# Moving convolution taps, gates, outputs and head projections between the half-loops in which cross attention starts

## The chip, the cores and the metric

One core of a Trainium2 chip runs the whole program. The metric is device time in microseconds (us), the median of several executions. The engines are PE (TensorE, matmuls and transposes), ACT (ScalarE, activations), DVE (VectorE), POOL (GpSimd) and SP (SyncE, which issues the loads). Each engine runs its own instruction stream in order and waits for the others by semaphores.

## The reference, cut to what matters

A pre-norm decoder of six sublayers on x, 4 batches of 256 rows by 128 columns. The first two matter here:

```python
x = x + _L0_attn_ref(_layernorm(x), ...)                 # state-space layer ("mamba"): in_proj, causal conv of 4 taps,
                                                         # silu, decays exp(segsum), Y = (C B^T * L) (x dt), y * silu(z), RMS norm, out_proj
x = x + _L0_xattn_ref(ctx_1024, _layernorm(x), mask, ...)# cross attention, 8 heads of 64
#   kv_input = concat([layer_norm(ctx), layer_norm(latents)])   512 keys per batch, queries are the 256 latents
#   q, k = l2norm(q) * q_scale, l2norm(k) * k_scale ; sim = q k^T * 8 ; out = softmax(sim) v ; layer_norm(out @ Wo)
```

The queries and half of the keys and values of a batch come from x after the first sublayer, so a batch's cross attention can start once that batch's first sublayer has ended. The other half of keys and values come from the context alone.

## The kernel before, in words

All of the first two sublayers is cut into steps, and one list, `ORDER`, gives the steps in the order in which every engine takes its own share of each. A step has a name and two numbers: `("sim", b, h)` is the score products of heads h and h+1 of batch b. The main part of the list is a loop over n, the half-loops: n = 8b + h. At every even n stands sim(b, h); then what the table `FIRST` has for n; then, at every even n from 4 on, `den` or `pv` of the sim steps four half-loops back; then what the table `LAST` has for n; then, from n = 8 on, the finishing steps of the batch before. The change rewrites these two tables and nothing else.

The steps, with what each engine does in them:

- in(g, c), g = 1 for batches 2 and 3 ("second pair"): input projection of channel group c. For c of 2 to 5 PE multiplies (L569), ACT applies the first tap and bias (L1051), DVE adds three more taps (L1328, L1330). silu(1, c) (L1056) and in(1, 0), in(1, 1), the gates z (L1059), need ACT's silu table, and exp_table (L1044) brings the exp table back.
- front b (PE L599 to L611, DVE L1349 to L1363), grow b (ACT exp, L1077), decay b (DVE L1368), back b (PE L618, L619; DVE L1374, L1378; ACT square L1082): the chain of the first sublayer for batch b, in this order.
- out b and gain b: output projection (PE L627, L631), mean square (DVE L1382), its root on POOL (L1685), the residual and the statistics of x (DVE L1388, L1225 to L1228), their root on POOL (L1690, L1691). rows2 b: the normalised rows (DVE L1234). latent b: PE transposes them (L638), DVE scales them (L1409).
- head(s, tile): keys or queries of 128 rows, s = 0 context keys, 1 latent keys, 2 queries; PE L496, DVE copy L1265 (s above 0), ACT square L993 and for s = 0 copy L995. sum: DVE L1271. root: POOL L1667, L1669, L1670. norm: DVE L1286 scales the queries. turn: PE transposes (L511), ACT copies (L969). value: PE L484, ACT L978.
- sim: PE L651, ACT 8 exponentials L1096. den: PE denominators L663 and half of the value products L521, DVE reciprocal L1417 and share L1279. pv: the other half. result b: output projection L674, DVE statistics L1426 to L1429, L1432, a root on POOL, L1439, then the next statistics. rows3, turn3, gates, cell belong to the third sublayer.

PE writes to eight banks: four are emptied by ACT, four by DVE. In each set a bank is used again only when the use four before it has been emptied. POOL takes its roots in the order of the list as well: those of head sums, of out and gain, and of result.

SP issues the next layers' weights once the statistics of all four batches (gain 3) are there.

Of the kernel before, what the change touches and what calls it, by code (L numbers as in the profile page):

```python
# [92 lines left out]
def decoder(nc, io):  # L93
    ctx = ExitStack()
    with ctx:
# [213 lines left out]
        def each(step, s, b):  # L309

            return [(step, s, 2 * b), (step, s, 2 * b + 1)]
# [8 lines left out]
        ORDER += each("head", 2, 0) + each("sum", 2, 0) + each("root", 2, 0) + each("head", 1, 0) + [("norm", 2, 0)] + each("sum", 1, 0) + [("norm", 2, 1)]  # L320
        ORDER += each("root", 1, 0) + [("value", 0, c) for c in (5, 6, 7)] + [("front", 1, 0)] + each("turn", 2, 0) + each("turn", 1, 0)

        FIRST = {0: [("grow", 1, 0), ("decay", 1, 0)], 2: [("out", 1, 0), ("gain", 1, 0)], 3: [("latent", 1, 0)], 4: [("back", 2, 0)], 6: [("rows2", 2, 0)],
                 8: [("latent", 2, 0)], 10: [("out", 3, 0), ("gain", 3, 0)], 16: [("latent", 3, 0)]}
        LAST = {0: [("in", 1, 3), ("back", 1, 0)] + each("head", 0, 1) + [("in", 1, 4)], 1: [("in", 1, 5)] + each("value", 1, 0),
                2: [("rows2", 1, 0)] + [("silu", 1, c) for c in (2, 3, 4, 5)] + [("in", 1, 0), ("in", 1, 1), ("exp_table", 1, 0)] + each("turn", 0, 1) + each("sum", 0, 1) + [("front", 2, 0), ("grow", 2, 0)],
                3: each("head", 2, 1) + [("decay", 2, 0)] + each("sum", 2, 1) + each("root", 2, 1),
                4: each("head", 1, 1) + each("norm", 2, 1), 5: [("out", 2, 0)] + each("turn", 1, 1) + [("gain", 2, 0)] + each("turn", 2, 1),
                6: [("front", 3, 0)] + each("sum", 1, 1) + each("root", 0, 1) + each("root", 1, 1) + each("value", 1, 1),
                7: [("grow", 3, 0)] + each("head", 0, 2) + [("decay", 3, 0)],  # L330
                8: each("turn", 0, 2) + each("sum", 0, 2) + each("head", 2, 2), 9: each("sum", 2, 2) + each("root", 2, 2) + [("back", 3, 0)],
                10: each("head", 1, 2) + each("norm", 2, 2), 11: each("turn", 2, 2) + each("turn", 1, 2) + each("sum", 1, 2),
                12: [("rows2", 3, 0)] + each("root", 0, 2) + each("value", 1, 2), 13: each("root", 1, 2) + [("halves", 0, 0)],
                14: each("head", 0, 3), 15: each("turn", 0, 3) + each("sum", 0, 3),
                16: each("head", 2, 3), 17: each("sum", 2, 3) + each("root", 2, 3), 18: each("head", 1, 3) + each("norm", 2, 3),
                19: each("turn", 2, 3) + each("turn", 1, 3) + each("sum", 1, 3), 20: each("root", 0, 3) + each("value", 1, 3), 21: each("root", 1, 3)}
        for n in range(B * XH + 9):
            b, h = n // XH, n % XH
            if n < B * XH and h % 2 == 0:
                ORDER.append(("sim", b, h))  # L340
            ORDER += FIRST.get(n, [])
            if h % 2 == 0 and 0 <= n - 4 < B * XH:
                ORDER.append((("den", "pv")[h // 2 % 2], (n - 4) // XH, (n - 4) % XH // 4))
            ORDER += LAST.get(n, [])

# [1388 lines left out]
def program(nc, arrays):  # L1734

    io = {}
    for name, a in arrays.items():
        io[name] = nc.dram_tensor("in_" + name, a.shape, mybir.dt.from_np(a.dtype), kind="ExternalInput").ap()
    for name in ("x", "ctx"):
        io[name] = io[name].rearrange("b (h p) d -> p (b h) d", p=P)  # L1740
    out = nc.dram_tensor("out_rows", (B, S, D), F32, kind="ExternalOutput").ap()
    io["out"] = out.rearrange("b (h p) d -> p (b h) d", p=P)
    decoder(nc, io)
# [98 lines left out]
```

## Time and profile before

| | us |
|---|---|
| median of 3 runs | 426.37 |
| the 3 runs | 422.38, 426.37, 426.50 |
| the profiled execution's own time | 424.38 |
| its span in the trace | 422.6 |

| engine | busy us | share of the span |
|---|---|---|
| PE | 363.4 | 86% |
| DVE | 252.8 | 60% |
| ACT | 223.4 | 53% |
| POOL | 86.8 | 21% |

The chain that ended last is PE for 66% of the span, DVE for 16%, ACT for 11%. The part that the change touches runs from about 55 us (first sim) to about 153 us (sim(2, 0), from which on the order is the same). A busy PE is not always a fast PE: the clock that it was granted is 1.0 (2.4 GHz) or 0.5 (1.2 GHz), and the rows below that give it say which.

### The profile page before, as it was taken

How to read it: one execution, taken by the hardware profiler on the slowest of the kernel's cores; microseconds unless marked ns; L12 is line 12 of the kernel's file. 1: busy time of each engine (PE TensorE's matmuls, PEld its weight loads, DVE VectorE, ACT ScalarE, POOL GpSimd, SP SyncE). 2: the span in 40 equal slices, each digit the busy share in tenths (PEclk: the TensorE clock that was granted, in tenths of full speed). 3: DMA queues.
4: the chain of work that ended last, by engine and by line, in shares of the span. 5: the costliest groups of instructions: out<-in, count | busy, mean ns of one | idle time of the engine just before them, and what ended most of it. 6: DMA issues, size and time to landing. Idle time of an engine off the chain costs nothing.

```text
span 422.6 us, 8336 instructions
## 1 busy us (share of the span) xinstructions
PE 363.4 (86%) x3250; PEld 225.9 (53%) x3250; DVE 252.8 (60%) x659; ACT 223.4 (53%) x417; POOL 86.8 (21%) x127
## 2 busy tenths in 40 slices
PE   2678959779898999899989798898878788799997
PEld 1365435546566555656666545444445554347637
DVE  4986755766675645623543575847783455677361
ACT  2676575965746685675606452587654333333220
POOL 3210830114622623170101120200200030010000
PEclk9969997989999999999999996999987889898999
DMA  8400000000004000000013000000000000000000
GB/s 258 173 1 2 1 2 0 0 2 2 0 2 134 23 2 0 2 2 2 2 20 150 0 2 2 2 2 3 3 2 3 2 0 0 0 2 0 26 0 25
DMA packets 4949, 8.99 MB, mean 21 GB/s; under 512 B 432, under 2 KB 3632, under 8 KB 4656
## 3 DMA queue, kind: packets, MB, share of 16 engines
q1 hardware_dynamic: 4912, 8.48, 6.0%
q8 instruction: 26, 0.43, 0.4%
q14 instruction: 11, 0.09, 0.1%
HBM read 7.95 MB, written 0.52 MB: 20 GB/s over the span
## 4 chain that ended last, share of the span: by engine, by line
PE 66%; DVE 16%; ACT 11%; issue 4%; DMA 2%; SPq 0%; POOL 0%; ACTq 0%; DVEq 0%
PE ps L521 6%; PE ps L651 6%; PE ps L496 5%; PE ps L938 4%; PE ps L918 4%; PE ps L663 4%; PE ps L920 3%; PE ps L484 3%; ACT regA L1152 2%; PE ps L511 2%; DMA cx<-in_ctx 2%; PE ps L674 2%; PE ps L731 2%; ACT regB L1096 2%; DVE regA L1328 2%
## 5 line engine op out<-in xcount | busy, mean ns | idle before, releaser
L1096 ACT ACTIVATE regA<-ps,shift,rnk 128x256 f32<-128x256 f32 x80 | 38.3, 577 | 9.5 <-PE ps L651 9.5
L1670 POOL TENSOR_TENSOR rnk<-ssq,half 128x8 f32<-128x8 f32 x24 | 40.4, 1682 | 2.0
L1530 DVE TENSOR_REDUCE regA<-ps 128x6 f32<-128x768 f32 (+1 forms) x36 | 30.6, 863 | 15.7 <-PE ps L807 15.5
L1152 ACT ACTIVATE regA<-ps 128x768 f32<-128x768 f32 (+1 forms) x40 | 25.9, 682 | 18.7 <-PE ps L811 18.6
L1655 POOL TENSOR_SCALAR rtmp<-mv 128x2 f32<-128x2 f32 x24 | 6.2, 260 | 136.8 <-DVE mv L1228 136.6
L1196 ACT ACTIVATE regA<-ps 128x512 f32<-128x512 f32 x18 | 10.8, 598 | 40.1 <-PE ps L918 40.1
L969 ACT ACTIVATE regA<-ps 128x256 f32<-128x256 f32 (+2 forms) x44 | 20.9, 505 | 13.0 <-PE ps L836 9.8
L1096 ACT ACTIVATE regB<-ps,shift,rnk 128x256 f32<-128x256 f32 x48 | 23.3, 577 | 2.9 <-PE ps L651 2.8
L1630 DVE TENSOR_TENSOR regA<-regA,ps 128x512 f32<-128x512 f32 x18 | 12.4, 687 | 15.9 <-PE ps L920 15.5
L918 PE MATMUL ps<-uT,regB 128*128 128x512 f32 x36 | 20.9, 664 | 0.0
L496 PE MATMUL ps<-w_x,uT 128*128 128x512 f32 x32 | 17.1, 666 | 3.3 <-DVE uT L1409 3.3
L1417 DVE RECIPROCAL regA<-ps 128x256 f32<-128x256 f32 x8 | 14.1, 1758 | 9.4 <-PE ps L663 9.4
L920 PE MATMUL ps<-uT,regB 128*128 128x512 f32 x36 | 19.6, 628 | 0.0
L474 PE MATMUL ps<-w_k,urow 128*128 128x128 f32 x40 | 8.8, 333 | 11.7 <-DMA w_k<-in_k 7.6
L651 PE MATMUL ps<-regA 64*128 64x256 f32 x128 | 17.1, 384 | 2.0 <-ACT regB L995 1.3
L1242 DVE TENSOR_TENSOR x<-x,ps 128x256 f32<-128x256 f32 x16 | 6.7, 416 | 20.0 <-PE ps L938 9.5
L938 PEld LDWEIGHTS ps<-regB,regA 128*128 128x128 f32 x144 | 17.3, 200 | 2.0 <-issue 1.5
L651 PE MATMUL ps<-regA,regB 64*128 64x256 f32 x128 | 18.1, 402 | 0.2 <-ACT regA L969 0.2
L969 ACT ACTIVATE regB<-ps 128x512 f32<-128x512 f32 (+1 forms) x25 | 11.7, 495 | 12.1 <-PE ps L547 4.8
L1279 DVE TENSOR_TENSOR regA<-ps,regA 128x256 f32<-128x256 f32 x16 | 6.8, 422 | 18.7 <-PE ps L521 15.1
L1656 POOL TENSOR_TENSOR rstd<-rtmp,half 128x2 f32<-128x2 f32 x24 | 17.4, 723 | 2.0
L938 PE MATMUL ps<-regB,regA 128*128 128x128 f32 x144 | 17.4, 283 | 0.0
(292 smaller groups left out, 895.3 us busy)
## 6 DMA issues: line engine op xcount, KB each, us to landing
regB<-in_e SPq DMA_DIRECT2D x1, 1736.0 KB, 6.8
w_x<-in_xw SPq DMA_DIRECT2D x1, 1219.0 KB, 10.6
w_l<-in_l SPq DMA_DIRECT2D x1, 773.0 KB, 10.7
regA<-in_h SPq DMA_DIRECT2D x1, 544.0 KB, 6.2
w_m<-in_m SPq DMA_DIRECT2D x1, 530.0 KB, 6.6
w_f<-in_f SPq DMA_DIRECT2D x1, 514.5 KB, 9.5
x<-in_x SPq DMA_DIRECT2D x2, 256.0 KB, 3.0
cx<-in_ctx SPq DMA_DIRECT2D x1, 512.0 KB, 8.1
```

The costliest lines, as they stand in the source:

```text
L496: pe.matmul(t, (uT[0] if s else cnT)[:, tile // 2, tile % 2 * P:(tile % 2 + 1) * P], w, start=True, stop=True)\
L521: last = pe.matmul(t[32 * g:32 * g + 32, :], of[:, at:at + 32], pT[4 * c + g][:, kt, :], start=(kt == 0), stop=(kt == 3))
L651: last = pe.matmul(banks[r][:, kt % 2 * 256:(kt % 2 + 1) * 256], keys[rows, :], qT[rows, c, at:at + S], start=True, stop=True)
L918: pe.matmul(t, w1, uT[0][:, 2 * p:2 * p + 2, :], start=True, stop=True).then_inc(act_full, 1)
L920: pe.matmul(t, w3, uT[0][:, 2 * p:2 * p + 2, :], start=True, stop=True).then_inc(vec_full, 1)
L938: last = pe.matmul(t[:, hf * P:(hf + 1) * P], hid[:, k, at:at + P], G["w_out"][:, k * P:(k + 1) * P], start=(k == 8), stop=(k == 7))
L969: act.activation(dst, src, ACT.Copy, scale=scale).then_inc(act_free, 1)
L1096: last = act.activation(pT[n % XH][:, 2 * v + kt, :], scores[:, kt, :], ACT.Exp, bias=shift[:, 1:2], scale=rnk[:, v, 2 * b + kt, n % XH:n ...
L1152: act.activation(pT1[:, (b - LAG) % 3, g:g + of.stop - of.start, :], scores[:, :, 0:3 * P], ACT.Exp, scale=1.0 / 11.3125)\
L1530: last = vec.tensor_reduce(mx[:, b % 2, i, heads, :], scores[:, :, 0:3 * P].rearrange("p g (m k) -> p g m k", m=3), AX.X, ALU.max)
L1656: pool.tensor_tensor(dst, tmp, half[:, 0:n], ALU.pow).then_inc(done, 1)
L1670: pool.tensor_tensor(rnk[:, s, tile, :], ssq[:, s, tile, :], half[:, 0:XH], ALU.pow).then_inc(rnk_ready, 1)
```

## The change

The steps are the same, with the same operands; only their places in the list differ. Batch 1's back moves from n = 0 to n = 1 and its out and gain from FIRST to LAST at n = 2, its rows2 to n = 3, its latent to n = 4. The silus, the gates and the two table changes of ACT move from n = 2 to n = 4. front and grow 2 move from n = 2 to 5, decay 2 from 3 to 6, back 2 from 4 to 7, out 2 from 5 to 9. The projections of batch 1 move one to two half-loops on, those of batch 2 one to two, and result 0 and rows3 0 stay.

```diff
-        FIRST = {0: [("grow", 1, 0), ("decay", 1, 0)], 2: [("out", 1, 0), ("gain", 1, 0)], 3: [("latent", 1, 0)], 4: [("back", 2, 0)], 6: [("rows2", 2, 0)],
-                 8: [("latent", 2, 0)], 10: [("out", 3, 0), ("gain", 3, 0)], 16: [("latent", 3, 0)]}
...
-                2: [("rows2", 1, 0)] + [("silu", 1, c) for c in (2, 3, 4, 5)] + [("in", 1, 0), ("in", 1, 1), ("exp_table", 1, 0)] + each("turn", 0, 1) + each("sum", 0, 1) + [("front", 2, 0), ("grow", 2, 0)],
...
-                8: each("turn", 0, 2) + each("sum", 0, 2) + each("head", 2, 2), 9: each("sum", 2, 2) + each("root", 2, 2) + [("back", 3, 0)],
-                10: each("head", 1, 2) + each("norm", 2, 2), 11: each("turn", 2, 2) + each("turn", 1, 2) + each("sum", 1, 2),
...
+        FIRST = {0: [("in", 1, 3), ("grow", 1, 0), ("decay", 1, 0)], 4: [("latent", 1, 0)], 9: [("out", 2, 0), ("gain", 2, 0)], 10: [("latent", 2, 0)],
+                 11: [("out", 3, 0), ("gain", 3, 0)], 16: [("latent", 3, 0)]}
...
+                2: each("turn", 0, 1) + each("sum", 0, 1) + [("in", 1, 5), ("out", 1, 0), ("gain", 1, 0)], 3: each("root", 0, 1) + [("rows2", 1, 0)],
+                4: each("head", 2, 1) + [("silu", 1, c) for c in (2, 3, 4, 5)] + [("in", 1, 0), ("in", 1, 1), ("exp_table", 1, 0)] + each("sum", 2, 1) + each("root", 2, 1),
...
+                10: each("head", 2, 2), 11: each("sum", 2, 2) + each("root", 2, 2),
+                12: each("head", 1, 2) + each("norm", 2, 2) + each("root", 0, 2), 13: each("turn", 2, 2) + each("turn", 1, 2) + each("sum", 1, 2) + [("halves", 0, 0)],
```

The first place is PE around latent 1 (L638). Before, from the end of out 1 (L631):

```order
L631 MATMUL ps<-w_k,uT 128x1 x4
L569 MATMUL ps<-uT,w_m 128x512 x2
L511 MATMUL ps<-w_k,urow 128x128 x8
L599 MATMUL ps<-w_k,regA 128x128 x8
L606 MATMUL ps<-w_k,regA 128x128 x4
L610 MATMUL ps<-regA 128x256
L611 MATMUL ps<-regA 128x128
L638 MATMUL ps<-w_k,urow 128x128 x2
L496 MATMUL ps<-w_x,uT 128x512 x2
L651 MATMUL ps<-regA,regB 128x256 x4
L651 MATMUL ps<-regA 128x256 x4
```

The same place in the change:

```order
L631 MATMUL ps<-w_k,uT 128x1 x4
L651 MATMUL ps<-regA,regB 128x256 x4
L651 MATMUL ps<-regA 128x256 x4
L638 MATMUL ps<-w_k,urow 128x128 x2
L663 MATMUL ps<-regA,maskf 32x256 x8
L663 MATMUL ps<-regA,w_k 32x256 x8
L521 MATMUL ps<-regA,regB 32x256 x8
L521 MATMUL ps<-regA 32x256 x8
L496 MATMUL ps<-w_x,uT 128x512 x2
L569 MATMUL ps<-uT,w_m 128x512 x2
```

The gates (L569), turns (L511) and front 2 (L599 to L611) that stood between out 1 and latent 1 are gone from there; sim(0, 4) alone stands between them, and den (L663, L521) comes ahead of the queries (L496).

The second place is DVE around result 0 (L1426 to L1439) in half-loops 11 and 12. Before:

```order
L1279 TENSOR_TENSOR regA<-ps,regA 128x256
L1265 COPY urow<-ps 128x512
L1265 COPY uT<-ps 128x512
L1286 TENSOR_TENSOR regB<-regB,rnk 128x512 x2
L1271 TENSOR_REDUCE ssq<-regA 128x8
L1271 TENSOR_REDUCE ssq<-regB 128x8
L1426 BN_STATS regA<-ps 128x6
L1427 BN_STATS regA<-ps 128x6
L1428 BN_AGGR regA<-regA 128x2
L1429 BN_AGGR regA<-regA 128x2
L1432 SCALAR_TENSOR_TENSOR regA<-ps,regA,w_x 128x128 x2
L1439 SCALAR_TENSOR_TENSOR x<-regA,x 128x128 x2
```

In the change:

```order
L1429 BN_AGGR regA<-regA 128x2
L1432 SCALAR_TENSOR_TENSOR regA<-ps,regA,w_x 128x128 x2
L1439 SCALAR_TENSOR_TENSOR x<-regA,x 128x128 x2
L1225 BN_STATS stats<-x 128x6
L1226 BN_STATS stats<-x 128x6
L1227 BN_AGGR mv<-stats 128x2
L1228 BN_AGGR mv<-stats 128x2
L1417 RECIPROCAL regA<-ps 128x256
L1279 TENSOR_TENSOR regA<-ps,regA 128x256
L1265 COPY urow<-ps 128x512
L1265 COPY uT<-ps 128x512
L1286 TENSOR_TENSOR regB<-regB,rnk 128x512 x2
```

Batch 2's key copies (L1265) and the scaling of its queries (L1286), on which PE's turns wait, stood ahead of result 0 and now stand behind it and behind the reciprocal of den(1, 0). On POOL the two roots of batch 2's queries, which stood well ahead, now stand directly ahead of result 0's root.

## Rows read from the trace of the kernel before

**Rows 1.** Busy us (instructions) by stretch: PE, PEld, DVE, ACT, POOL; PE clock, DMA.
```profile
55.00:83.00 28.00, 21.79 (x106) 13.19 (x106) 15.99 (x34) 20.83 (x37) 3.50 (x5) 0.88 0.00 1
...
112.40:137.40 25.00, 22.06 (x213) 14.83 (x212) 15.89 (x29) 16.15 (x32) 9.34 (x10) 1.00 0.20 58
```

**Rows 2.** PE in order of time: start, us, instructions, idle before and releaser.
```profile
63.12 1.13 PE L618 MATMUL ps<-regA,cx 128*64 128x256 f32 x4 [5.03 <-DVE regA L1368]
65.93 3.51 PE L496 MATMUL ps<-w_x,cnT 128*128 128x512 f32 x4
...
86.22 3.61 PE L496 MATMUL ps<-w_x,uT 128*128 128x512 f32 x4 [2.64 <-DVE uT L1409]
...
97.37 1.98 PE L496 MATMUL ps<-w_x,uT 128*128 128x512 f32 x4
...
112.42 1.13 PE L651 MATMUL ps<-regA,regB 64*128 64x256 f32 x8
114.87 1.14 PE L651 MATMUL ps<-regA 64*128 64x256 f32 x8 [1.32 <-ACT regB L995]
...
144.77 1.13 PE L651 MATMUL ps<-regA,regB 64*128 64x256 f32 x8
...
152.65 1.13 PE L651 MATMUL ps<-regA,regB 64*128 64x256 f32 x8
```

**Rows 3.** The same busy table for PE alone, in steps of 2 us, with its clock.
```profile
68.00:70.00 2.00, 2.00 (x5) 0.74 0.00 0
...
88.00:90.00 2.00, 2.00 (x5) 0.62 0.00 0
```

**Rows 4.** Chain of waits, in order of time: start, us, what.
```profile
72.88 1.93 PE ps L651 x16
...
139.33 1.86 PE ps L663 x32
141.20 1.73 PE ps L521 x32
```

**Rows 5.** ACT in order of time.
```profile
56.14 3.76 ACT L1096 ACTIVATE regA<-ps,shift,rnk 128x256 f32<-128x256 f32 x8 [0.39 <-PE ps L651]
59.75 1.52 ACT L1077 ACTIVATE regA<-regA 128x1536 f32<-128x1536 f32 x1
...
67.67 0.63 ACT L1082 ACTIVATE uT<-urow 128x512 f32<-128x512 f32 x1 [5.73 <-DVE urow L1378]
...
77.75 1.28 ACT L1056 ACT_TABLE_LOAD   x1
79.04 2.19 ACT L1056 ACTIVATE regA<-regA 128x512 f32<-128x512 f32 x4
...
103.93 3.76 ACT L1096 ACTIVATE regB<-ps,shift,rnk 128x256 f32<-128x256 f32 x8
```

**Rows 6.** DVE in order of time.
```profile
61.31 1.76 DVE L1368 TENSOR_TENSOR regA<-regA 128x1536 f32<-128x1536 f32 x1 [4.48 <-ACT regA L1077]
62.98 1.52 DVE L1328 SCALAR_TENSOR_TENSOR regA<-ps,w_m,regA 128x510 f32<-128x510 f32 x2
...
76.72 0.16 DVE L1382 TENSOR_SCALAR regA<-ps 128x2 f32<-128x2 f32 x1 [0.92 <-PE ps L631]
...
80.20 0.60 DVE L1234 TENSOR_SCALAR urow<-x,mv,rstd 128x128 f32<-128x128 f32 x2 [1.10 <-POOL rstd L1691]
...
95.78 1.76 DVE L1417 RECIPROCAL regA<-ps 128x256 f32<-128x256 f32 x1 [0.30 <-PE ps L663]
...
132.75 1.28 DVE L1286 TENSOR_TENSOR regB<-regB,rnk 128x512 f32<-128x512 f32 x2
...
139.44 0.61 DVE L1439 SCALAR_TENSOR_TENSOR x<-regA,x 128x128 f32<-128x128 f32 x2 [0.58 <-POOL regA L1656]
```

**Rows 7.** POOL in order of time.
```profile
124.12 0.24 POOL L1667 TENSOR_SCALAR ssq<-ssq 128x8 f32<-128x8 f32 x1 [7.69 <-DVE ssq L1271]
124.44 1.67 POOL L1670 TENSOR_TENSOR rnk<-ssq,half 128x8 f32<-128x8 f32 x1
```

More of the change, by code:

```diff
@@ L321, in decoder @@
         ORDER += each("root", 1, 0) + [("value", 0, c) for c in (5, 6, 7)] + [("front", 1, 0)] + each("turn", 2, 0) + each("turn", 1, 0)
-        FIRST = {0: [("grow", 1, 0), ("decay", 1, 0)], 2: [("out", 1, 0), ("gain", 1, 0)], 3: [("latent", 1, 0)], 4: [("back", 2, 0)], 6: [("rows2", 2, 0)],
-                 8: [("latent", 2, 0)], 10: [("out", 3, 0), ("gain", 3, 0)], 16: [("latent", 3, 0)]}
-        LAST = {0: [("in", 1, 3), ("back", 1, 0)] + each("head", 0, 1) + [("in", 1, 4)], 1: [("in", 1, 5)] + each("value", 1, 0),
-                2: [("rows2", 1, 0)] + [("silu", 1, c) for c in (2, 3, 4, 5)] + [("in", 1, 0), ("in", 1, 1), ("exp_table", 1, 0)] + each("turn", 0, 1) + each("sum", 0, 1) + [("front", 2, 0), ("grow", 2, 0)],
[L327 to L330, printed above, removed]
-                8: each("turn", 0, 2) + each("sum", 0, 2) + each("head", 2, 2), 9: each("sum", 2, 2) + each("root", 2, 2) + [("back", 3, 0)],
-                10: each("head", 1, 2) + each("norm", 2, 2), 11: each("turn", 2, 2) + each("turn", 1, 2) + each("sum", 1, 2),
-                12: [("rows2", 3, 0)] + each("root", 0, 2) + each("value", 1, 2), 13: each("root", 1, 2) + [("halves", 0, 0)],
-                14: each("head", 0, 3), 15: each("turn", 0, 3) + each("sum", 0, 3),
@@ new lines, in decoder @@
+        FIRST = {0: [("in", 1, 3), ("grow", 1, 0), ("decay", 1, 0)], 4: [("latent", 1, 0)], 9: [("out", 2, 0), ("gain", 2, 0)], 10: [("latent", 2, 0)],
+                 11: [("out", 3, 0), ("gain", 3, 0)], 16: [("latent", 3, 0)]}
+        LAST = {0: each("head", 0, 1) + [("in", 1, 4)], 1: each("value", 1, 0) + [("back", 1, 0)],
+                2: each("turn", 0, 1) + each("sum", 0, 1) + [("in", 1, 5), ("out", 1, 0), ("gain", 1, 0)], 3: each("root", 0, 1) + [("rows2", 1, 0)],
+                4: each("head", 2, 1) + [("silu", 1, c) for c in (2, 3, 4, 5)] + [("in", 1, 0), ("in", 1, 1), ("exp_table", 1, 0)] + each("sum", 2, 1) + each("root", 2, 1),
+                5: each("head", 1, 1) + [("front", 2, 0), ("grow", 2, 0)],
+                6: each("norm", 2, 1) + each("sum", 1, 1) + each("root", 1, 1) + each("turn", 1, 1) + each("turn", 2, 1) + [("decay", 2, 0)],
+                7: [("back", 2, 0), ("front", 3, 0)] + each("value", 1, 1) + each("head", 0, 2),
+                8: [("grow", 3, 0)] + each("turn", 0, 2) + each("sum", 0, 2) + [("decay", 3, 0)], 9: [("rows2", 2, 0), ("back", 3, 0)],
+                10: each("head", 2, 2), 11: each("sum", 2, 2) + each("root", 2, 2),
+                12: each("head", 1, 2) + each("norm", 2, 2) + each("root", 0, 2), 13: each("turn", 2, 2) + each("turn", 1, 2) + each("sum", 1, 2) + [("halves", 0, 0)],
+                14: each("root", 1, 2) + [("rows2", 3, 0)] + each("value", 1, 2) + each("head", 0, 3), 15: each("turn", 0, 3) + each("sum", 0, 3),
```

## The prediction

> **What bounds the kernel now.** I read the totals of the page first: PE is busy for 363.4 of 422.6 us and leads the chain. Then the stretches. From 55 to 83 us PE is busy for 21.8 of 28 us at a mean clock of 0.88, and from 112.4 to 137.4 for 22.1 of 25 us at full clock [rows 1]. No engine is full there, so the work stands still for waits between engines. PE's own order of time names them: 5.03 us before back 1 (L618), on DVE's decay; 2.64 us before the queries (L496), on DVE's latent; 1.32 us in sim(1, 0) [rows 2]. The first two cost more than their length. After the 5.03 us the clock is half until about 69 us (mean 0.74 from 68 to 70), after the 2.64 us until between 88 and 90 (0.62) [rows 3]; four records of L496 took 3.51 and 3.61 us there against 1.98 at full clock [rows 2]. The wait of 1.32 us brought no fall. So up to about 16 us of waits and half clock lie between 55 and 153 us, and the change can at most win these. It adds and removes no instruction and no transfer, except that merged rows split differently. The question is only where the waits stand afterwards.
>
> **The change, walked through.** I take each step's own duration from the trace, put it into the new order, and let it start when its engine is free, its input is there and its bank is empty. The results are estimates, good to some tenths each. A sim is 1.93 us of PE [rows 4] and 3.76 of ACT [rows 5]. A den is 1.86 and each half of the values 1.73 on PE [rows 4], a projection of two tiles 1.98 [rows 2] with 0.2 of overlap. DVE takes 1.76 for a decay, 1.76 for a reciprocal, 0.64 for scaling one tile of queries, and 2.3 for the taps of one group (1.52 for two of them [rows 6] and 0.75 for the third). From the mean square of out to the end of rows2, through two roots on POOL, it is 80.20 + 0.60 - 76.72 = 4.1 us [rows 6]. The two roots of a pair of head tiles keep POOL for 2 x (0.24 + 1.67 + 0.1) = 4.0 us [rows 7].
>
> *Half-loops 0 to 2, a gain.* in(1, 3) now stands ahead of grow 1, so ACT's exp starts at 60.5 instead of 59.75 [rows 5] and DVE puts 2.3 us of taps ahead of decay 1: it ends at 64.6 instead of 61.31 + 1.76 = 63.1 [rows 6]. Meanwhile PE has the context keys, two projections and the values to do (until 62.1) and waits 2.5 us instead of 5.0. ACT, which stood idle for 5.73 us before the square of back 1 [rows 5], does its copies there. sim(0, 2) starts on PE at 66.3 instead of 72.9 [rows 4]; its exponentials, held by that square, at 69.3 instead of 73.97, 4.7 us ahead. If half clock follows the 2.5 us wait, back 1 and this sim end some 1.5 us later, but PE then waits less for the banks of the turns (70.3), so that costs nothing further.
>
> *Half-loops 2 to 4, given back.* in(1, 5) now stands ahead of out 1 on DVE, and its first tap stands behind the turn copies on ACT, which end at 74.1. ACT gives it at 74.9, DVE ends the taps at 77.2, and only then comes out 1: rows2 1 ends 4.1 us later, at 81.3, against 80.8 before. PE has ended out 1 and sim(0, 4) at 76.2, and next in its row is latent 1. It waits 5.1 us. What filled that place before (two gate projections, turns, front 2) stands behind now. The wait is as long as the 5.03 that cost the clock, so I take half clock again for about as long as PE needs den(0, 0): it ends at 85.4, the first share at 87.4. Behind it queue the queries of batch 1, the squares of those on ACT, and behind these the silus. ACT, which ended sim(0, 4) at 79.2, stands idle for ten us, then has table load 1.28, silus 2.19 [rows 5], gates 1.0 and the second table load in one piece until 96.2. The exponentials of sim(0, 6) start at 98.7, still 5.2 us ahead of 103.93 [rows 5], because front 2 and its exp come out just in time; turns and back 2 wait for their banks and for decay 2 (1.5 and 1.3 us in all). sim(1, 0) starts on PE at 110.0 instead of 112.42 [rows 2], with out 2 (1.7 us of PE) still to do. Net of it, 0.7 us ahead on PE and about 1.5 on ACT.
>
> *Half-loops 8 to 11.* DVE is in one piece from 114.1 to 124.9: reciprocal, share, two sums, decay 3, out 2 and its rows2 (4.1), back 3. ACT's square of back 3 waits for the end of it, and the exponentials of sim(1, 2) stand behind that square: 125.5 instead of 126.9. Out 3's mean square is at 128.9. Result 0 and sim(1, 4) come at 128.8 and 130.6 on PE; before, the latter was at 137.4. Of these 6.8 us, 3.6 are work not yet done (batch 2's latent keys, 1.8, and its two pairs of turns, 1.8): 3.2 us ahead.
>
> *Half-loops 11 to 13, the step that decides.* Gain 3 leaves DVE at 131.3; the sums of batch 2's queries end at 131.9 and 132.5. POOL takes their two roots, 4.0 us, until 136.0, and only then the root of result 0, 1.0 us. DVE has done result 0's statistics by 133.7 and stands at L1439 for it, where it waited 0.58 us before [rows 6] and waits 3.4 now. Then come that residual and statistics (1.3), the reciprocal and share of den(1, 0) (2.1), the two key copies (1.2) and the first tile of queries (0.64): ready at 142.4 to 142.8. PE has done sim(1, 4), den, first values and batch 2's keys by 137.9. It stands 4.7 us before the turns. Nothing on PE can pass them. With full clock after it, sim(1, 6) starts at 144.7, where it stood at 144.77 [rows 2], but with values 1 of batch 2 (1.73 us) not done; with half clock, as after 5.03 us, at 146.3. From there PE is nearly full: sim(2, 0) comes at 153.9 or at 156.0, instead of 152.65 [rows 2]. After it the order is the old one and PE is full, so I let the shift stand to the end.
>
> *The sum.* +1.2 us with full clock after the second stall, +3.3 with half. Of the two I take the second: 4.7 us is nearest to the 5.03 us row. Other unknowns: a stall on PE costs in clock between nothing (1.32 us row) and half of some 6 us, 3 us (63.1 to 69), and there are three stalls, of which I counted two: -3 to +1.5. The walk's own error over 90 us I take at 2 us either way, rather late than early.
>
> **A rule beside the rows.** The rows show the fall after 2.64 and 5.03 us of waiting. The Trainium skill (TensorE: Matmul & The Clock Gate, What's actually happening) says that the chip judges activity on a free-running clock of its own, so that the same stall falls differently in different executions. By it the same kernel has executions with +1.2 and with +3.3; the sum above takes the second.
>
> **The rivals.** (a) *The lead is kept.* If DVE's result 0 is not held by POOL's two roots, or key copies reach PE by 138, the 3.2 us ahead at sim(1, 4) stay: 424.4 - 3.2 = 421.2. For it: 5.03 us of wait truly go. Against: both orders that hold it are fixed by the list. It decides if PE's wait before the third pair of turns is under 1.5 us. 0.20. (b) *Both stalls cool PE for long and ACT's block of silus pushes the exponentials of sim(0, 6) to 101 or later:* another 1.8 us of half clock at den(0, 0) and as much on ACT, 424.4 + 3.3 + 3.6 = 431.3. For it: den's first instruction comes just after a wait as long as the longest. 0.15. (c) *The shift is taken up later:* waits that PE still has between 153 and 230 us absorb it, 424 to 425.5. Against: from 137 on PE is busy nearly without a gap. 0.15. That the order does not change as said can't be: the lists show it.
>
> **The numbers.** Forecast with 0.50: the profiled execution's 424.38 + 3.3 = 427.7, and as its time stands 2.0 us below the median of the three, a little more for the median: 428.0. Low: case (a) against the lower of the before runs, 422.5. High: case (b) plus the median's 2 us, 433.5. One per cent is 4.3 us, about what a measurement here can tell from no change. (b) whole (0.15) and 0.15 of the forecast's half lie above it: slower 0.30. Of (a) 0.12 gain more than that when the walk errs the other way: faster 0.12. The rest, 0.58, is within.
>
> **What would show it.** Right: PE waits about 5 us before L638 at 76 to 81 us and about 4.7 us before L511 (regB) near 138 to 143, on DVE L1286; L1439 waits 3 us or more for POOL; sim(1, 4) starts by 131 to 132; ACT has a hole of 8 to 10 us from 79. Wrong: if latent 1 comes before 79 us, the taps of in(1, 5) did not hold out 1; if L1439 waits under 1 us, the roots on POOL were early, and case (a) follows. If the clock is 1.0 after both stalls, the sum is +1 or less.

## The result and the profile after

The change is slower, by little: 426.89 us median of 20 runs against 424.22 us of 20 runs of the kernel before; the ratio is 1.006 with a 95% interval of 1.0034 to 1.0086. That is 2.7 us by the medians. The forecast was 428.0 us in a range of 422.5 to 433.5. The profiled execution took 426.18 us with a span of 424.4; before it was 424.38 and 422.6. The ratios, here and below, are taken against runs of the kernel before made beside each kernel, without the executions that are over 1.5% above the fastest of their kernel.

| | before | after |
|---|---|---|
| first sim on PE starts | 54.92 | 55.32 |
| sim(0, 2) | 72.81 | 66.53 |
| sim(0, 4) | 89.76 | 74.52 |
| sim(0, 6) | 102.79 | 95.72 |
| sim(1, 0) | 112.42 | 111.23 |
| sim(1, 4) | 137.34 | 132.68 |
| sim(1, 6) | 144.77 | 148.48 |
| sim(2, 0) | 152.65 | 158.07 |
| first sim to sim(2, 0) | 97.7 | 102.8 |
| sim(2, 0) to the end of the span | 269.95 | 266.33 |

A start alone says little, as the steps between differ; sim(2, 0) is the first place that has the same work behind it in both. There the change is 5.0 us later, counted from the first sim. The end is only 1.8 us later.

PE after the change, in order of time (start, us, instructions, idle before and what ended it); these rows answer to [rows 2]:

```profile
65.03 0.66 PE L618 MATMUL ps<-regA,cx 128*64 128x256 f32 x4 [2.25 <-DVE regA L1368]
...
81.12 0.69 PE L638 MATMUL ps<-w_k,urow 128*128 128x128 f32 x2 [4.61 <-DVE urow L1234]
81.75 1.94 PE L663 MATMUL ps<-regA,maskf 128*32 128x256 f32 x16
83.45 1.93 PE L663 MATMUL ps<-regA,w_k 128*32 128x256 f32 x16
85.16 1.93 PE L521 MATMUL ps<-regA,regB 128*32 128x256 f32 x16
...
144.96 1.88 PE L511 MATMUL ps<-w_k,regB 128*128 128x128 f32 x8 [4.77 <-DVE regB L1286]
```

The wait of 5.03 us before back 1 is down to 2.25, and the 2.64 us before the queries are gone. In their place stand 4.61 us before latent 1 and 4.77 us before the turns of batch 2's queries. The granted clock of PE (last number but two) at the places behind them, against [rows 3] before:

```profile
82.00:84.00 2.00, 2.00 (x24) 0.50 0.04 8
84.00:86.00 2.00, 2.00 (x24) 0.50 0.00 0
144.00:146.00 2.00, 1.04 (x6) 0.77 0.01 4
146.00:148.00 2.00, 2.00 (x11) 0.50 0.00 0
```

Both waits are followed by half clock: a group of 16 denominator products takes 1.93 us where sixteen take 1.05 at full clock.

DVE ahead of the first of the two waits, and then ACT:

```profile
74.78 1.53 DVE L1328 SCALAR_TENSOR_TENSOR regA<-ps,w_m,regA 128x510 f32<-128x510 f32 x2 [4.79 <-ACT regA L1051]
...
77.00 0.15 DVE L1382 TENSOR_SCALAR regA<-ps 128x2 f32<-128x2 f32 x1
...
80.47 0.60 DVE L1234 TENSOR_SCALAR urow<-x,mv,rstd 128x128 f32<-128x128 f32 x2 [1.09 <-POOL rstd L1691]
```

```profile
89.83 0.63 ACT L993 ACTIVATE regA<-regB 128x512 f32<-128x512 f32 x1 [10.39 <-DVE regB L1265]
...
99.61 3.72 ACT L1096 ACTIVATE regB<-ps,shift,rnk 128x256 f32<-128x256 f32 x8
```

The taps of in(1, 5) (L1328) wait 4.79 us for their first tap on ACT, and the mean square of out 1 (L1382), whose products PE has ended by about 74.6, starts only behind them at 77.00.

On DVE and POOL around result 0, the rows that answer to [rows 6, 7]:

```profile
135.16 0.61 DVE L1432 SCALAR_TENSOR_TENSOR regA<-ps,regA,w_x 128x128 f32<-128x128 f32 x2
139.59 0.61 DVE L1439 SCALAR_TENSOR_TENSOR x<-regA,x 128x128 f32<-128x128 f32 x2 [3.82 <-POOL regA L1656]
140.92 1.73 DVE L1417 RECIPROCAL regA<-ps 128x256 f32<-128x256 f32 x1
143.03 0.68 DVE L1265 COPY urow<-ps 128x512 f32<-128x512 f32 x1
144.22 1.28 DVE L1286 TENSOR_TENSOR regB<-regB,rnk 128x512 f32<-128x512 f32 x2
```

```profile
134.42 0.24 POOL L1667 TENSOR_SCALAR ssq<-ssq 128x8 f32<-128x8 f32 x1
134.74 1.67 POOL L1670 TENSOR_TENSOR rnk<-ssq,half 128x8 f32<-128x8 f32 x1
136.71 1.67 POOL L1670 TENSOR_TENSOR rnk<-ssq,half 128x8 f32<-128x8 f32 x1
138.46 0.23 POOL L1655 TENSOR_SCALAR regA<-regA 128x2 f32<-128x2 f32 x1
```

POOL takes the roots of batch 2's queries from 134.4 to 138.4 and only then result 0's (L1655). DVE stands 3.82 us at L1439, where it stood 0.58 before [rows 6], and behind it stand the reciprocal, the key copies and the scaling that PE waits for.

Where the last 3.6 us came back is seen by PE's busy time over the part from sim(2, 0) to the end, of before and then of after:

```profile
152.65:422.60 269.95, 239.32 (x2401) 0.95 0.03 10
```

```profile
158.07:424.40 266.33, 236.04 (x2401) 0.96 0.03 10
```

The same 2401 records, in the same order, were busy for 239.32 us in the one execution and for 236.04 in the other: 3.3 of the 3.6 us are the granted clock, not the change. PE's idle time in this part, the rest of it, is 30.6 and 30.3 us. How much the clock makes from one execution of the same kernel to the next, the 20 runs of the change show: those at a mean clock of 0.956 took 425.1 to 426.8 us, those at 0.944 429.1 to 429.7, the one at 0.940 430.2.

### The profile page after: what moved, and what is told of

Its sections match the earlier page's. It is cut to its first block, busy times and chain, and to the rows that moved or that the text cites. A ratio compares the mean times of both kernels' runs of the same rounds, so it can differ in the third digit from the quotient of the medians.

```text
span 424.4 us, 8336 instructions
## 1 busy us (share of the span) xinstructions
PE 360.4 (85%) x3250; PEld 225.0 (53%) x3250; DVE 252.4 (59%) x659; ACT 222.2 (52%) x417; POOL 86.4 (20%) x127
## 4 chain that ended last, share of the span: by engine, by line
PE 61%; DVE 18%; ACT 12%; issue 5%; POOL 3%; DMA 1%; DVEq 0%; ACTq 0%; POOLq 0%
PE ps L521 6%; PE ps L651 5%; PE ps L918 4%; PE ps L938 4%; PE ps L663 4%; PE ps L920 3%; PE ps L496 3%; PE ps L484 3%; DVE regA L1328 3%; ACT regA L1152 2%; PE ps L731 2%; PE ps L511 2%; PE ps L796 2%; ACT regA L1096 1%; PE ps L674 1%
## 5 line engine op out<-in xcount | busy, mean ns | idle before, releaser
L1530 DVE TENSOR_REDUCE regA<-ps 128x6 f32<-128x768 f32 (+1 forms) x36 | 30.6, 864 | 15.5 <-PE ps L807 15.3
L1655 POOL TENSOR_SCALAR rtmp<-mv 128x2 f32<-128x2 f32 x24 | 6.2, 258 | 135.0 <-DVE mv L1228 134.8
L521 PE MATMUL ps<-regA,regB 128*32 128x256 f32 x160 | 17.6, 407 | 0.0
L1328 DVE SCALAR_TENSOR_TENSOR regA<-ps,w_m,regA 128x510 f32<-128x510 f32 (+1 forms) x16 | 11.9, 746 | 9.1 <-ACT regA L1051 8.8
```

The source lines that it names most:

```text
L521: last = pe.matmul(t[32 * g:32 * g + 32, :], of[:, at:at + 32], pT[4 * c + g][:, kt, :], start=(kt == 0), stop=(kt == 3))
L1328: after(vec.scalar_tensor_tensor(out=dst[:, :, j:], in0=src[:, :, 0:S - j], scalar=M["conv_w"][:, 4 * k + 3 - j:4 * k + 4 - j], in1=dst[:, ...
L1530: last = vec.tensor_reduce(mx[:, b % 2, i, heads, :], scores[:, :, 0:3 * P].rearrange("p g (m k) -> p g m k", m=3), AX.X, ALU.max)
```

## The experiments

The theory was that the change's opening is a gain (2.25 instead of 5.03 us before back 1) and that two later placements give it back: in(1, 5) ahead of out 1, which makes latent 1 late, and batch 2's keys and query roots around result 0. The rivals were that such a wait, if taken away, would only come back in the next step, and that half clock costs nothing because ACT and DVE set the pace. For every kernel I read the distance from the first sim to sim(2, 0) on PE, since what lies before and behind it is the same program and moves with the clock alone.

| kernel | first sim to sim(2, 0), us | median, us (runs) | before, beside it | ratio to before |
|---|---|---|---|---|
| before | 97.7 | 424.22 (20) | | 1 |
| the change | 102.8 | 426.89 (20) | 424.22 | 1.006 (1.0034 to 1.0086) |
| out 1 first | 95.0 | 421.25 (10) | 423.62 | 0.9967 (0.9923 to 1.0011) |
| keys before result 0 | 96.1 | 421.64 (10) | 423.62 | 0.9976 (0.994 to 1.0012) |
| roots behind result 0 | 99.9 | 427.76 (4) | 423.62 | 1.0155 (1.006 to 1.025) |
| filler at latent 1 | 101.6 | 428.72 (4) | 423.62 | 1.0148 (1.0067 to 1.023) |
| filler at the turns | 101.1 | 426.95 (4) | 424.19 | 1.0115 (0.998 to 1.0251) |
| opening alone, in before | 93.1 | 418.42 (10) | 423.00 | 0.9924 (0.9884 to 0.9965) |
| out 1 first and keys first | 88.6 | 412.18 (6) | 423.00 | 0.9803 (0.974 to 0.9865) |
| the same, back 3 before rows2 2 | 88.8 | 413.27 (4) | 424.19 | 0.9807 (0.9708 to 0.9905) |

The fourth column is the median of the runs of the kernel before that were made beside each kernel; the ratio is not the quotient of the two medians. The distance is read from one trace of each kernel, and two traces can differ in it by the clock alone. Behind sim(2, 0) PE's idle time is 30.3 to 30.8 us in all ten traces, whether the distance is 88.6 or 102.8; what differs there is its busy time for the same 2401 records, 236.0 to 239.3 us.

### Out 1 ahead of the turns and of in(1, 5)

```diff
-2: each("turn", 0, 1) + each("sum", 0, 1) + [("in", 1, 5), ("out", 1, 0), ("gain", 1, 0)], 3: each("root", 0, 1) + [("rows2", 1, 0)],
+2: [("out", 1, 0), ("gain", 1, 0)] + each("turn", 0, 1) + each("sum", 0, 1), 3: [("rows2", 1, 0)] + each("root", 0, 1) + [("in", 1, 5)],
```

> The change, with out 1 and gain 1 ahead of the turns and of in(1, 5), which goes behind rows2 1 in half-loop 3. Theory (taps hold out 1, latent 1 holds PE): rows2 1 ends at about 76 us instead of 81, PE's wait of 4.6 us before L638 falls under 1 us and no half clock follows (1.7 to 3.3 us), so the step that starts den(0, 0) comes 6 to 8 us earlier than in the change. Of it 2 to 4 us reach sim(2, 0), as DVE's row from the reciprocal to back 3 and the wait before the turns at 140 us stay: 421 to 425 us. Rival (the lead is eaten by the second stall alone, as PE only waits longer there): den(0, 0) early, sim(2, 0) within 1 us of the change, time as the change.

PE in that kernel:

```profile
78.15 0.44 PE L638 MATMUL ps<-w_k,urow 128*128 128x128 f32 x2 [0.45 <-DVE urow L1234]
78.52 1.07 PE L663 MATMUL ps<-regA,maskf 128*32 128x256 f32 x16
...
139.15 1.72 PE L511 MATMUL ps<-w_k,regB 128*128 128x128 f32 x8 [4.78 <-DVE regB L1286]
```

The wait before latent 1 is 0.45 us instead of 4.61, and den(0, 0) runs at full clock (1.07 instead of 1.94). The way to sim(2, 0) is 7.8 us shorter (95.0 against 102.8), more than the 2 to 4 I gave it: DVE's row around back 3 was not a floor, as all of it moved forward together. The rival falls. The edit puts the turns, the taps and two roots behind out 1 at once, so it shows what this placement costs and not each of the three. The second wait is there as before, 4.78 us. The first sim itself came at 57.26 instead of 55.32, at half clock earlier on, which hides 1.9 us of the gain in this profile.

### Batch 2's keys and query scaling ahead of result 0

```diff
-11: each("sum", 2, 2) + each("root", 2, 2),
-12: each("head", 1, 2) + each("norm", 2, 2) + each("root", 0, 2),
+11: each("sum", 2, 2) + each("root", 2, 2) + each("head", 1, 2) + each("norm", 2, 2),
+12: each("root", 0, 2),
```

> The change, with batch 2's latent keys and the scaling of its queries moved ahead of result 0 (half-loop 11 instead of 12). Theory (the 4.8 us of PE before the turns come from result 0 and the reciprocal standing ahead of the key copies on DVE): the wait before L511 falls under 1 us, no half clock follows, sim(1, 6) starts 5 to 6.5 us earlier, sim(2, 0) 4 to 6 us earlier, the time 3 to 6 us below the change, 421 to 424. Rival (DVE is full there and the wait only moves to another step): sim(1, 6) less than 2 us earlier, time as the change.

PE and then DVE in that kernel:

```profile
138.99 1.09 PE L511 MATMUL ps<-w_k,regB 128*128 128x128 f32 x8
```

```profile
135.52 0.69 DVE L1286 TENSOR_TENSOR regB<-regB,rnk 128x512 f32<-128x512 f32 x1 [0.81 <-POOL rnk L1670]
137.77 0.69 DVE L1286 TENSOR_TENSOR regB<-regB,rnk 128x512 f32<-128x512 f32 x1 [1.56 <-POOL rnk L1670]
140.37 0.61 DVE L1439 SCALAR_TENSOR_TENSOR x<-regA,x 128x128 f32<-128x128 f32 x2 [0.57 <-POOL regA L1656]
```

PE does not wait before the turns any more. DVE now waits 0.81 and 1.56 us for the roots it needs, result 0 comes behind them, and PE has sim(1, 4) and den(1, 0) to do meanwhile. sim(1, 6) starts at 141.09 instead of 148.48, of which 0.6 us is the earlier first sim: 6.8. To sim(2, 0) it is 6.7 us less. Of this, 0.3 us is there at sim(0, 6) already, as the clock came back a little sooner behind latent 1; some 6.3 us are the edit. The rival, that the wait would move, falls. The edit moves the keys on PE and ACT as well as on DVE, so it shows what the whole placement costs.

### Only POOL's two roots behind result 0

```diff
-11: each("sum", 2, 2) + each("root", 2, 2),
-12: each("head", 1, 2) + each("norm", 2, 2) + each("root", 0, 2),
+11: each("sum", 2, 2),
+12: each("root", 2, 2) + each("head", 1, 2) + each("norm", 2, 2) + each("root", 0, 2),
```

> The change, with only the two roots of batch 2's queries put behind result 0 on POOL; DVE, ACT and PE keep their orders. Theory (POOL's two roots hold result 0): L1439 waits about 0.6 us instead of 3.8, and PE's wait before the turns falls from 4.8 to about 1.5 us with no half clock: time 2 to 5 us below the change. Rival (DVE's own row behind result 0, reciprocal and copies, sets the wait): L1439 waits less but the turns start within 1 us of the change, and the time stays.

DVE and then PE in that kernel:

```profile
136.57 0.61 DVE L1439 SCALAR_TENSOR_TENSOR x<-regA,x 128x128 f32<-128x128 f32 x2 [0.58 <-POOL regA L1656]
137.90 1.72 DVE L1417 RECIPROCAL regA<-ps 128x256 f32<-128x256 f32 x1
141.21 0.69 DVE L1286 TENSOR_TENSOR regB<-regB,rnk 128x512 f32<-128x512 f32 x1
143.46 0.69 DVE L1286 TENSOR_TENSOR regB<-regB,rnk 128x512 f32<-128x512 f32 x1 [1.56 <-POOL rnk L1670]
```

```profile
141.95 0.66 PE L511 MATMUL ps<-w_k,regB 128*128 128x128 f32 x4 [1.55 <-DVE regB L1286]
144.20 0.66 PE L511 MATMUL ps<-w_k,regB 128*128 128x128 f32 x4 [1.59 <-DVE regB L1286]
```

L1439 waits 0.58 us, as before the change, and the first turn starts 3.0 us earlier (141.95 against 144.96). The second tile of queries then waits 1.56 us for its own root, so PE waits twice, 1.55 and 1.59 us, at full clock. To sim(2, 0) 2.9 us are won of the 6.7: turning round the order on POOL alone wins under half of what moving keys and scaling wins. Of what is left, 1.55 us is PE waiting for DVE, which has the reciprocal, the share and the copies behind result 0 and no gap before L1286; 1.59 us is a wait for the second root, which this edit itself made late. So it is no clean division of the stall between POOL and DVE. In the time of four runs none of the gain shows (425.5 to 430.3 us): the end-to-end gain of this edit alone is not shown.

### Filler in the two waits

These two kernels issue extra products whose result nothing uses.

```diff
+                    t = vec_bank(("uT", 2, b))
+                    if b == 1:
+                        for _ in range(5):
+                            pe.matmul(t, M["in_w"][:, 0:P], uT[0][:, 2:4, :], start=True, stop=True)
                     pe.wait_ge(ln_rows, 4 * 2 + b + 1)
```

> The change, with five matmuls of 512 columns, whose results are overwritten and used by nothing, on PE in the wait before latent 1. Theory (that wait costs its length and, apart from it, a fall of the clock): the clock stays 1.0, den(0, 0) and the first share take 3.4 instead of 6.2 us, the queries start 2 to 3 us earlier with the wait as long as before; 0 to 2.5 us of it reach the end. Rival (the fall costs nothing, as ACT and DVE set the next steps): the exponentials of sim(0, 6) start within 0.5 us of the change.

```profile
78.88 4.56 PE L638 MATMUL ps<-uT,w_m 128*128 128x512 f32 x10
83.92 1.07 PE L666 MATMUL ps<-regA,maskf 128*32 128x256 f32 x16
...
87.51 1.99 PE L496 MATMUL ps<-w_x,uT 128*128 128x512 f32 x4
```

From the transposes of latent 1 to the queries it is 3.95 us (83.56 to 87.51) instead of 6.82 (81.12 to 87.94): half clock costs 2.9 us there. sim(0, 6) comes 2.8 us earlier, counted from the first sim, and so do its exponentials on ACT (99.19 behind a first sim at 57.67, against 99.61 behind 55.32), so the rival falls at this place. Only 1.2 us of it is left at sim(2, 0). In this execution the clock fell again at about 102 us, behind the waits of the turns (1.18, 0.28 and 0.28 us): PE's clock was 0.57 from 102 to 104 and 0.58 from 104 to 106. With the four runs' spread the end says nothing.

The second filler stands ahead of the wait for the first turned queries:

```diff
+                if (s, tile) == (2, 4):
+                    n = for_act.number[("sim", 13, 1)]
+                    pe.wait_ge(act_free, n + 1)
+                    fill = ps[:, (n + 1) % 4 * 512:((n + 1) % 4 + 1) * 512]
+                    for _ in range(5):
+                        pe.matmul(fill, M["in_w"][:, 0:P], uT[0][:, 0:2, :], start=True, stop=True)
                 if s == 2:
                     pe.wait_ge(query_ready, tile + 1)
```

> The change, with five matmuls of 512 columns, whose results are overwritten and used by nothing, on PE in the wait before the turns of batch 2's queries. The filler starts when the exponentials of sim(1, 4) have emptied their banks (about 138 us) and lasts 4.3 us. Theory (the second wait costs its 4.8 us and, apart from that, half clock for the turns, 1.7 us): the turns still start when DVE's L1286 has come, but take 1.8 instead of 3.4 us, and sim(1, 6) and sim(2, 0) come 1.5 to 1.8 us earlier than in the change. Rival (the next steps wait for ACT's copies, not for PE): sim(1, 6) starts less than 0.5 us earlier.

```profile
139.06 4.45 PE L507 MATMUL ps<-uT,w_m 128*128 128x512 f32 x10
144.00 1.26 PE L517 MATMUL ps<-w_k,regB 128*128 128x128 f32 x8 [0.48 <-DVE regB L1292]
```

The turns still start when DVE has done (144.00 with a first sim that was 0.6 us earlier), take 2.1 us instead of 3.5 to sim(1, 6), and sim(1, 6) comes 1.8 us earlier from the first sim, sim(2, 0) 1.6. Of both, 0.4 us is there at sim(0, 6) already and has nothing to do with this filler. So the second stall is 4.8 us of wait and 1.4 of clock, under the 1.7 that I expected, and the rival, under 0.5 us, falls.

### The opening alone, in the kernel before

```diff
-        FIRST = {0: [("grow", 1, 0), ("decay", 1, 0)], ...
-        LAST = {0: [("in", 1, 3), ("back", 1, 0)] + each("head", 0, 1) + [("in", 1, 4)], 1: [("in", 1, 5)] + each("value", 1, 0),
+        FIRST = {0: [("in", 1, 3), ("grow", 1, 0), ("decay", 1, 0)], ...
+        LAST = {0: each("head", 0, 1) + [("in", 1, 4)], 1: each("value", 1, 0) + [("back", 1, 0), ("in", 1, 5)],
```

> The kernel before with only the opening of the change: in(1, 3) ahead of grow 1, back 1 behind the context keys and the values of batch 1, in(1, 5) behind back 1. Theory (the opening is a gain that the later parts of the change gave back): PE's first wait before L618 falls from 5.0 to about 2.3 us, without half clock behind it, ACT's hole before the square of back 1 from 5.7 to about 3 us, and sim(2, 0) comes 3 to 6 us earlier: 419 to 422 us. Rival (the opening only shifts the wait to the next step on PE, latent 1 or the queries): sim(2, 0) within 1 us of the kernel before, time the same.

```profile
64.99 0.66 PE L618 MATMUL ps<-regA,cx 128*64 128x256 f32 x4 [2.25 <-DVE regA L1368]
...
79.50 0.41 PE L638 MATMUL ps<-w_k,urow 128*128 128x128 f32 x2 [0.96 <-DVE regA L1351]
82.55 2.98 PE L496 MATMUL ps<-w_x,uT 128*128 128x512 f32 x4 [2.64 <-DVE uT L1409]
```

The first wait is 2.25 us, and the later waits are those of before, 0.96 and 2.64 us, 4 us earlier. Half clock did follow the 2.25 us, against the expectation: the two products behind back 1 (L569) took 2.08 us, where they take 1.02 at full clock. To sim(2, 0) it is 4.6 us less than before, and the time 0.9924 of before (0.9884 to 0.9965). So the change's remaining moves cost 102.8 - 93.1 = 9.7 us: more than the opening gains.

### Both edits together

> The change with both edits: out 1 ahead of the turns and of in(1, 5), and batch 2's keys and query scaling ahead of result 0. From the first sim to sim(2, 0) the kernel before takes 97.7 us, the change 102.8, the first edit alone 95.0, the second alone 96.1. Theory (two waits at different places, each with its own fall of the clock): the gains add, 102.8 - 7.8 - 6.7 = 88 us, 87 to 90, and 9 to 10 us less than before at the end: about 414 us. Rival (both edits win the same time, as PE has work for only one): 94 to 95 us to sim(2, 0), 420 us.

102.8 - 88.6 = 14.2 us, where the two apart gave 7.8 and 6.7: the stalls add and so do their cures. No wait of PE between the first sim and sim(2, 0) is longer than 2.25 us. The time is 412.18 us, 0.9803 of before (0.974 to 0.9865): it beats both kernels.

### In it, back 3 ahead of rows2 2

```diff
-9: [("rows2", 2, 0), ("back", 3, 0)],
+9: [("back", 3, 0), ("rows2", 2, 0)],
```

> The kernel with both edits (out 1 first, keys ahead of result 0), and in half-loop 9 back 3 ahead of rows2 2. Theory (ACT's hole of 7.3 us before the square of back 3 comes from DVE's row, in which rows2 2 stands with its wait of 1.2 us for POOL): L1378 of batch 3 ends 1.8 us earlier, the hole falls to about 5.5 us, the exponentials of sim(1, 2) start 1.8 us earlier, and 0 to 1.5 us of it reach sim(2, 0): 411 to 412 us. Rival (rows2 2 and latent 2 become late instead): PE waits 1 us or more longer before L638 and the time is 412 to 413.5 us.

ACT, the square of back 3 and the exponentials behind it, in this kernel and then in the one with both edits:

```profile
117.42 0.63 ACT L1082 ACTIVATE uT<-urow 128x512 f32<-128x512 f32 x1 [5.51 <-DVE urow L1378]
117.96 3.74 ACT L1096 ACTIVATE regA<-ps,shift,rnk 128x256 f32<-128x256 f32 x8
```

```profile
118.67 0.63 ACT L1082 ACTIVATE uT<-urow 128x512 f32<-128x512 f32 x1 [7.33 <-DVE urow L1378]
119.21 3.74 ACT L1096 ACTIVATE regA<-ps,shift,rnk 128x256 f32<-128x256 f32 x8
```

The hole is 1.8 us shorter, as expected, and nothing of it reaches sim(2, 0): 88.8 against 88.6 us. PE's wait before latent 2 is 0.79 instead of 0.59 us. ACT was not what the path went through there; neither the theory's gain nor the rival's longer wait of 1 us is seen, though the time of 413.27 us lies where the rival had put it.

## Why the prediction was right, and where not

The sign and both new waits came as forecast. That the size is near too (2.7 us measured by the medians, 3.3 in the sum) is in part luck: the shift at sim(2, 0) was put too small, and that it would stand to the end did not hold in the profiled pair. Taking the steps of its own text:

- *Opening.* Forecast: PE waits 2.5 us, sim(0, 2) at 66.3. Measured 2.25 and 66.53. The opening alone is worth 4.6 us, shown in the kernel before. That half clock behind this wait would cost nothing further came true as well: where it did follow (keys before result 0, filler at the turns) back 1 to sim(0, 4) took 9.57 and 9.61 us against 9.49 in the change, as PE then waited 0.43 and 0.49 us for the banks of the turns instead of 1.99.
- *Half-loops 2 to 4.* Forecast: rows2 1 ends at 81.3, PE waits 5.1 us, half clock for den(0, 0), queries at 87.4, ACT idle for ten us. Measured 81.07, 4.61, half clock, 87.94, 10.39. Moving out 1 forward took the wait away and 7.8 us with it, so it is shown that this placement makes the stall. The half clock there cost 2.9 us.
- *Half-loops 6 to 11.* Forecast: sim(1, 0) at 110.0, out 3's mean square at 128.9. Measured 111.23 and 130.90. The first sim was 0.4 us later; the rest, 0.8 and then 1.6 us, is what the walk left out. Most of it stood before DVE's long row, which began at 115.75 instead of 114.1: PE waited 2.0 us for the turns of batch 1, one by one, where I had 1.5, and 0.33 within sim(1, 0), where I had nothing. Two more waits that I had set to nothing, 0.76 us before back 3 and 0.59 before latent 2, come behind it. How much of the lateness each made is not separated. I had said rather late than early, and it was late: sim(1, 4) came at 132.68, outside the 131 to 132 that were to show the prediction right.
- *The step that decides.* Forecast: L1439 waits 3.4 us, PE 4.7, with half clock after. Measured 3.82, 4.77, half clock. Moving the keys and the scaling ahead of result 0 removed it; reordering POOL alone won under half as much. The text named both terms. Its price of the half clock was too high: it had 3.3 - 1.2 = 2.1 us at sim(2, 0), though its own two starts of sim(1, 6), 144.7 and 146.3, differ by 1.6, and the filler measured 1.4.
- *Rival (a)*, the lead is kept, had its point at 1.5 us of wait before the turns; the wait was 4.77. The kernel with the keys first has no such wait, but it is ahead of before by 97.7 - 96.1 = 1.6 us at sim(2, 0), not by the 3.2 of this rival. *Rival (b)* wanted both stalls cooled, which they were, and the exponentials of sim(0, 6) at 101 or later; they started at 99.61.
- *The sum.* This is where the text was wrong in two places that hid each other. It had +3.3 us at sim(2, 0); it was +5.4 by the absolute time, +5.0 from the first sim. And it let the shift stand to the end because PE is full there; the end was +1.8. The shift stands as far as 263 us (5.4 us for the same product at 263.0 and 268.5) and goes in two places: it falls to 2.7 between 310 and 322, comes back to 4.0 by 339, and falls to 1.8 between 382 and 391 us. At both the execution before fell to half clock (0.50 from 316 to 320 and from 384 to 386) and this one did not. So the absorbing that rival (c) spoke of happened in the profiled pair, not by waits that gave way, but by the clock. Had the clock been alike, the profiled pair would differ by about 5 us; the medians of 20 runs differ by 2.7. That waits behind sim(2, 0) take up the shift is ruled out for the profiled executions: PE's idle time there is 30.3 to 30.8 us in all ten, at any distance. The 2.3 us between 5.0 and 2.7 are then a matter of the clock, before or behind sim(2, 0), and how it averages over unprofiled executions the runs don't show; in the other kernels the difference of the medians is up to 2.0 us off the difference of the distances, either way.
- The baseline: the text set the profiled 424.38 two us below the median of three runs. Over 20 runs the median is 424.22, so the profiled execution was the typical one and the 2.0 us between it and the three runs were scatter. 424.22 + 3.3 = 427.5 would have been nearer than 428.0. The range was not drawn as its text says either: rival (a) was to end at 421.2 us, below the low end of 422.5 that was to hold it.
- *The rule on the free-running clock* (the Trainium skill, TensorE: Matmul & The Clock Gate, What's actually happening): the traces agree. The same wait of 2.25 us before L618 left the clock at 1.0 in the change and was followed by half clock in the kernel with the filler at latent 1. Nine traces have this wait; in the change and with the roots behind result 0 the clock stayed at 1.0, in the other seven it fell.

```profile
66.00:68.00 2.00, 2.00 (x22) 1.00 0.00 0
68.00:70.00 2.00, 0.52 (x6) 1.00 0.00 0
```

```profile
66.00:68.00 2.00, 0.63 (x8) 1.00 0.00 0
68.00:70.00 2.00, 2.00 (x16) 0.53 0.00 0
```

The first two rows are PE in the change, the last two in the filler kernel, whose back 1 began at 67.37.

## What to carry to other kernels

When steps are moved in one list for several in-order engines, read for each engine the row behind the moved step: here 2.3 us of taps, with the wait for their input, in front of a short step on DVE, and two roots in front of another on POOL, stood on the way to a PE instruction that nothing could pass. A stall of PE has a second price, the clock behind it (2.9 and 1.4 us at the two stalls here), and the two stalls here, at different places, added. To judge such a change, measure from one marker to the first instruction that has the same work behind it; the rest of the program moved by more than the gain looked for (266.3 to 269.95 us for the same instructions).

## What had not been expected of the hardware

- Transposes alone brought the clock back. From 144.96 to 148.48 us PE did nothing but L511, at 0.50 from 146 to 148 and until 148.5; from 148.5 to 149 the mean was 0.99, and sim(1, 6) ran at full speed from its first group (1.13 us). With out 1 first and with the filler at latent 1 the clock came back within that group (1.32 and 1.50 us). The Trainium skill (TensorE: Matmul & The Clock Gate, Part 4: PE-mode transpose) says that the fast clock does not engage for transposes in TensorE's transpose mode. The trace calls L511 a MATMUL and does not show whether that mode is on; if it is, this trace differs, and the measurement decides.
- The spread of one unchanged program with the clock: 425.1 us at a mean clock of 0.956 and 430.2 at 0.940, 1.2% in 20 runs of the change. A single comparison of two executions can't resolve a gain of 3 us here.
